# Graph aggregation and experts: edges sorted in five chunks instead of four, gate products behind the first expert tile

### What does this kernel compute?

```python
msg = edge_val[:, None] * feat_in[edge_col]            # 50,000 gathered rows
aggr = jax.ops.segment_sum(msg, edge_row, num_segments=3125)
aggr = aggr + (1.0 + eps) * feat_in
h = jnp.maximum(aggr @ W1 + b1, 0.0) @ W2 + b2         # then relu and a normalisation
x = x + h_normalised
...
top_p, top_idx = jax.lax.top_k(softmax(xt @ Wr + br), 2)
h = gelu(einsum('end,edh->enh', xe, W1) + b1)          # 8 experts, 256 -> 1024 -> 256
y = einsum('enh,ehd->end', h, W2) + b2
out = x + weighted sum of the two chosen experts' rows
```

### What does the change do?

The chunks are 48, 72, 80, 88 and 103 columns. In the steps this is 72, 96, 104, 112 and 128, so 512, where it was 104, 128, 128 and 128, so 488. In the expert stage, TensorE computes the gate products after the first tile's `up`, not ahead of the first `turn`; VectorE converts the last weights right after the slots, then builds two of five batches of gate one-hots, splits the first two tiles, and builds the other three. The gate one-hots have new homes in memory, and the load of the b2 table waits for the first two tiles' transposes.

```diff
-    CH = (80, 104, 104, EC - 288)
+    CH = (48, 72, 80, 88, EC - 288)
...
-        slot_gt = RA[:, XR * D:XR * D + RC * 3 * FT // 2].bitcast(BF16).rearrange("p (h k n c) -> p h k n c", k=3, n=FT, c=2)
+        GTF = SCH * 3 * FT // 2
+        gt_homes = [RB[:, at + GTF * c:at + GTF * (c + 1)] for c in range(3)]
+        assert at + 3 * GTF <= NT * D
+        gt_homes += [RA[:, 4 * P * 8 + GTF * c:4 * P * 8 + GTF * (c + 1)] for c in range(RC // SCH - 3)]
...
             sp.wait_ge(w_done, len(CONV) + 2 * len(LATE))
+            sp.wait_ge(ft_mm, 2 + 2)
             sp.dma_start(b2_tab, b2.rearrange("e d -> (e d)").partition_broadcast(P)).then_inc(b2_in, 16)
...
-            for c in range(RC):
-                if c % SCH == 0:
-                    pe.wait_ge(slot_gate_built, c // SCH + 1)
-                m = mm(bank[5][:, 0:3 * FT], slot_lo[:, c // 2, :, c % 2],
-                       slot_gt[:, c // 2, :, :, c % 2].rearrange("p k n -> p (k n)"), start=c == 0, stop=c == RC - 1)
-            m.then_inc(gates_mm, 1)
...
             turn(1, 1, 1)
             ex = experts(0)
             up(0, 0, ex[0])
+            for c in range(RC):
+                if c % SCH == 0:
+                    pe.wait_ge(slot_gate_built, c // SCH + 1)
+                m = mm(bank[5][:, 0:3 * FT], slot_lo[:, c // 2, :, c % 2],
+                       slot_gt[c // SCH][:, c % SCH // 2, :, :, c % 2].rearrange("p k n -> p (k n)"),
+                       start=c == 0, stop=c == RC - 1)
+            m.then_inc(gates_mm, 1)
             turn(2, 2, 1)
             up(1, 1, ex[1])
...
             dve.nop().then_inc(slots_ready, 1)
-            for c in range(RC // SCH):
-                (four one-hot operations, as gate_hots below)
-            dve.wait_ge(gates_mm, 1)
-            (slot_gate from the products, as gates below)
             for j in range(2):
                 late(2 * len(LATE) - 2 + j)
+            def gate_hots(c): ...
+            def gates(): ...
...
+            for c in range(2):
+                gate_hots(c)
             x_low(0, 0)
             x_low(1, 1)
+            for c in range(2, RC // SCH):
+                gate_hots(c)
+            gates()
             h_parts(0, 0)
```

More of the change, by code:

```diff
@@ L313, in moe_gnn_program @@
         assert at + RC * FT <= NT * D
-        slot_gt = RA[:, XR * D:XR * D + RC * 3 * FT // 2].bitcast(BF16).rearrange("p (h k n c) -> p h k n c", k=3, n=FT, c=2)
+        GTF = SCH * 3 * FT // 2
+        gt_homes = [RB[:, at + GTF * c:at + GTF * (c + 1)] for c in range(3)]
+        assert at + 3 * GTF <= NT * D
+        gt_homes += [RA[:, 4 * P * 8 + GTF * c:4 * P * 8 + GTF * (c + 1)] for c in range(RC // SCH - 3)]
+        slot_gt = [home.bitcast(BF16).rearrange("p (h k n c) -> p h k n c", k=3, n=FT, c=2) for home in gt_homes]
         rep_b = biasT[:, :].bitcast(BF16).rearrange("p (n c) -> p n c", c=2)
@@ L1860, in _, with gate_hots, gates @@
             dve.nop().then_inc(slots_ready, 1)
-            for c in range(RC // SCH):
[L1862 to L1867, removed]
-            dve.wait_ge(gates_mm, 1)
[L1869 to L1873, removed]
             for j in range(2):
                 late(2 * len(LATE) - 2 + j)
+            def gate_hots(c):
+                gt = slot_gt[c]
+                link(dve.tensor_tensor(gt[:, :, 0, :, :], number(FT), per(hi_b, c, FT), ALU.is_equal))
+                dve.tensor_tensor(gt[:, :, 1, :, :], gt[:, :, 0, :, :], per(gate_2, c, FT), ALU.mult)
+                dve.tensor_tensor(gt[:, :, 2, :, :], gt[:, :, 0, :, :], per(gate_3, c, FT), ALU.mult)
+                dve.tensor_tensor(gt[:, :, 0, :, :], gt[:, :, 0, :, :], per(gate_1, c, FT), ALU.mult
+                                  ).then_inc(slot_gate_built, 1)
+            def gates():
+                dve.wait_ge(gates_mm, 1)
+                link(dve.tensor_scalar(slot_gate[:, :], bank[5][:, 0:FT], 1.0 / WSCALE, None, ALU.mult))
+                for k in (1, 2):
+                    link(dve.scalar_tensor_tensor(out=slot_gate[:, :], in0=bank[5][:, k * FT:(k + 1) * FT], scalar=1.0 / WSCALE,
+                                                  in1=slot_gate[:, :], op0=ALU.mult, op1=ALU.add))
+                dve.nop().then_inc(gates_ready, 1)
             def x_low(t, q):
```

### Where does the old version spend its time?

One profiled execution on the slowest core, in us unless ns is written; L12 is line 12 of the kernel. 1 busy time (PEld: TensorE's weight loads), 2 busy tenths in 40 slices (PEclk: granted clock), 3 DMA queues, 4 the chain that ended last, 5 costly groups with the idle time before them and its releaser, 6 DMA issues.

```text
span 1231.6 us, 26263 instructions
## 1 busy us (share of the span) xinstructions
PE 879.1 (71%) x6929; PEld 616.0 (50%) x6930; DVE 756.2 (61%) x1719; ACT 521.1 (42%) x1648; POOL 660.3 (54%) x668
## 2 busy tenths in 40 slices
PE   2384287557576466655579968884489999999994
PEld 1031043234233233323358747764377887887883
DVE  4665179666776556666466674996845555555553
ACT  7983168105453036640011004653045555555552
POOL 3845666564665666666666655441124445454542
PEclk9985589867788768896665579995599999999998
DMA  4114322224232333323344323552022232323231
GB/s 127 64 49 129 98 77 78 79 87 100 85 85 79 87 87 89 90 84 88 123 152 154 118 93 97 167 161 87 18 59 46 43 51 44 50 43 48 46 47 22
DMA packets 59615, 102.51 MB, mean 83 GB/s; under 512 B 10298, under 2 KB 43048, under 8 KB 59400
## 3 DMA queue, kind: packets, MB, share of 16 engines
q0 software_dynamic: 29520, 65.96, 22.1%
q1 hardware_dynamic: 30008, 35.55, 9.1%
HBM read 84.27 MB, written 17.20 MB: 82 GB/s over the span
## 4 chain that ended last, share of the span: by engine, by line
PE 52%; DVE 20%; issue 11%; another core or an unknown queue 5%; ACT 4%; DVEq 3%; DMA 2%; POOL 1%; SPq 1%; POOLq 0%; ACTq 0%
PE bank L1062 8%; PE bank L900 5%; PE bank L898 5%; PE bank L861 4%; PE bank L1048 4%; PE bank L1050 4%; PE bank L1049 4%; DVE RA L1619 4%; PE bank L899 4%; PE bank L911 3%; PE bank L1064 3%; DVE Wall L1619 3%; DVEq L1610 2%; DVE RB L1604 2%
## 5 line engine op out<-in xcount | busy, mean ns | idle before, releaser
L735 POOL DMA_INDIRECT Wall<-xl_d,gbuf x391 | 393.0, 1005 | 244.6 <-SPq L604 127.0
L1149 ACT ACTIVATE Wall<-Wall 128x128 f32<-128x128 f16 (+1 forms) x782 | 229.9, 384 | 266.8 <-DVE Wall L1537 167.7
L898 PE MATMUL bank<-Wall,RB 128*128 x488 | 166.3, 341 | 150.6 <-DVE Wall L1619 91.4
L1619 DVE TENSOR_TENSOR RA<-RA,bank 128x256 f32 x244 | 101.9, 418 | 210.3 <-PE bank L900 93.9
L789 POOL DMA_INDIRECT out_dram<-RA,slot_tok x56 | 100.9, 1801 | 163.3 <-ACT RA L1266 144.5
L1260 ACT ACTIVATE RA<-bank,b1T 128x128 f32<-128x128 f32 x448 | 127.7, 368 | 122.0 <-PE bank L1050 122.0
L1048 PE MATMUL bank<-RA,Wall 128*128 128x128 f16 x896 | 175.2, 220 | 3.4 <-DVE RA L1881 3.4
L1049 PE MATMUL bank<-RA,Wall 128*128 128x128 f16 x896 | 175.1, 220 | 0.0
L1050 PE MATMUL bank<-RA,Wall 128*128 128x128 f16 x896 | 175.1, 220 | 0.0
L1062 PE MATMUL bank<-Wall,RA 128*128 x448 | 169.1, 379 | 2.6 <-DVE RA L1888 0.9
L899 PE MATMUL bank<-Wall,RB 128*128 x488 | 166.6, 341 | 4.9 <-issue 4.9
(11 more groups left out here) (331 smaller groups left out, 1519.6 us busy)
## 6 DMA issues: line engine op xcount, KB each, us to landing
stage<-in_L_ffn_W SPq DMA_DIRECT2D x10, 1024.0 KB
Wall<-xl_d,gbuf POOLq DMA_INDIRECT x391
Wall<-in_L_ffn_W SPq DMA_DIRECT2D x6, 1024.0 KB, 6.6
Wall<-in_x SPq DMA_DIRECT2D x4, 640.0 KB, 7.0
xl_d<-Wall SPq DMA_DIRECT2D x4, 640.0 KB
out_dram<-RB SPq DMA_DIRECT2D x4, 640.0 KB
xn_d<-RA SPq DMA_DIRECT2D x4, 640.0 KB
RB<-in_x SPq DMA_DIRECT2D x1, 1792.0 KB
```

Source lines behind the costliest of these rows:

```text
L735: pool.indirect_dma_start(out=ring[:, t % RING * 2 * D:(t % RING + 1) * 2 * D], out_offset=None, in_=xl_d, in_offset=bass.IndirectOffsetOn ...
L898: mm(o, high, ring[:, bass.ds(at, D)], start=True, stop=False)
L1149: last = act.activation(hi_word[:, n % SR, k * S:(k + 1) * S], hi_hot[:, n // HB % 2, n % HB // 2, 0:S, n % 2], ACT.Copy, scale=pay[k][:, ...
L1619: dve.tensor_tensor(a, a, agg_out(n), ALU.add).then_inc(agg_added, 1)
```

### How fast was the old version?

| | |
|---|---|
| median of 3 runs | 1236.48 us (1233.38 to 1237.67) |
| the profiled execution, its own time | 1233.39 us |
| its span | 1231.6 us |
| TensorE / VectorE / ScalarE / GpSimd busy | 71% / 61% / 42% / 54% |
| mean granted TensorE clock | 0.82 of full speed |
| first gather of edge rows issued | 103.09 us |
| first product of the experts | 896.05 us |

### What did the forecast say?

The step loop, not GpSimd's issue, was taken to limit the aggregation. Its terms summed to -18 + 18 + 5 - 5 = 0 and the experts gave -3 us: 1236.5 - 3 = 1233.5 us, range 1217 to 1251.

### Faster or slower?

Slower: a run takes 2.1% more time than it did.

The change makes the kernel slower: 1261.05 us (median of 8 runs, 1258.56 to 1265.17) against 1235.66 us (median of 8, 1233.38 to 1239.40), a ratio of 1.0207 with a 95% interval of 1.0187 to 1.0227. That is 25 us more, where 2 to 3 us less was forecast. The profiled execution took 1258.53 us, with a span of 1256.8 us; before it was 1233.39 and 1231.6 us.

The account below looks back on a forecast made before the run.

Parts of the forecast that it names:

- The first gather comes 18 us earlier: First sort: chunk 0 shrinks from 80 to 48 columns at ScalarE's 0.55 us each, so gathers start about 18 us earlier.
- What is gained at the first gather is still there at the end: Sort and aggregation: the sum counts the first gather's 18 us earlier start in full, as -18 us.
- 24 more steps cost 18 us: Aggregation loop: a fifth chunk raises the steps from 488 to 512, and the 24 added steps cost 18 us.
- 5 us come back from the refilling ring: Aggregation, at a chunk's end: a tail without gathers lets the ring of tiles refill, taking 5 us back.
- The price of 0.76 us a step: Aggregation loop: one step costs a product triple and an addition, 0.34 + 0.42 = 0.76 us.
- A fifth ranking costs about 5 us: Ranking for the added chunk: some 5 us more of small VectorE work.
- Sorting more columns within the loop cancels against narrower products: Sorting in the loop: 32 more columns, but matched against 96 to 128 steps in place of 128 throughout, which cancels.
- The experts gain 3 us: Expert stage: first product 6 us earlier, gate products of about 4.7 us between two tiles; in all -3 us.
- The earlier rise of the clock: Expert stage: some gain called likely from a clock that rises earlier, included in the -3 us.
- The way to the other side: Ranking squeezed into 48 steps: TensorE and VectorE wait at hand-overs, a step costs 1.3 us, 1250 us; slower overall given 0.36.

### Why was the prediction wrong?

**The main cause.** A fifth chunk adds work and waiting to the aggregation's loop, and the shorter first chunk, which was to pay for that, gives nothing back. From the first addition to the last the loop grew from 630.6 to 666.7 us, 36.1 us. With a fifth chunk alone, the first one left at 80 columns, it took 653.5 us, 22.9 us more, and the kernel took 1259.6 us, a ratio of 1.0213 (1.0196 to 1.0230): 25.5 of the 28.4 us that the five chunks of the change cost without the experts' part. Of the 22.9 us, 24 empty steps added to the old kernel account for 13.2 us. The shorter first chunk brings the first addition 9.0 us forward, to 106.1 us, and makes the loop 13.2 us longer still (666.7 - 653.5), so it takes back more than it gave. In sum -9.0 + 22.9 + 13.2 = +27.1 us at the last addition; the experts' 3 us go off that, and the router stage adds 1.

Step by step, as the prediction put them:

- *The first gather comes 18 us earlier, since ScalarE paces the first sort at 0.55 us a column.* Wrong in size: 8.7 us. The pace of ScalarE held (0.5 us a column), but with 48 columns VectorE became the one that is waited for. ScalarE's idle time behind VectorE rose from 5.6 to 15.6 us, as the second chunk's ranking has to be done while 48 columns are sorted, and not 80. The row of 54 activations in a chain had shown who was the limit with 80 columns, not with 48.
- *What is gained at the first gather is still there at the end.* This is the step that failed. The chain of waits showed that the first gather followed from the first sort. It did not show that the end follows from the first gather. The loop did start 9.0 us earlier, and was still 6.6 us ahead at the tenth addition. At the twentieth it was 1.4 us behind: these ten additions took 19.6 us in place of 11.6, with 16.1 us of VectorE's work in them in place of 8.4. At the 72nd it stood at 236.6 us, where it was 236.8. What the short first chunk no longer sorts ahead of the loop has to be sorted and ranked within it. Of two kernels with five chunks, the one that began to add 10.5 us earlier ended its additions 2.8 us later. With the third chunk's ranking spread wide, the early one (first addition at 105.9 us) and the late one (116.3 us) ended them together, at 769.8 us in the profiled executions.
- *24 more steps cost 18 us, and 5 us come back from the refilling ring.* The size came out: 24 steps without work cost 17.1 us where they stood, 0.71 us each, and the loop as a whole grew by 13.2 us. The price of 0.76 us a step was luck in part. It took 0.34 us for a product triple, but that is the mean of one product, line 898; in the page of the kernel before, the other two of the triple have rows of their own:

```profile
L899 PE MATMUL bank<-Wall,RB 128*128 x488 | 166.6, 341 | 4.9 <-issue 4.9
L900 PE MATMUL bank<-Wall,RB 128*128 x488 | 166.1, 340 | 3.5 <-issue 3.5
```

- *A fifth ranking costs about 5 us.* Mis-sized, as far as the runs can tell: 9.7 us with its hand-over and all else that a fifth chunk brings, the difference of the loop with a real fifth chunk and with 24 empty steps. It is known to some 3 us only.
- *Sorting more columns within the loop cancels against narrower products.* For ScalarE the busy time in the loop rose by 9.4 us, to 210 of 667 us, far from full. For VectorE it doesn't cancel. It has 32.5 us more to do in the loop, and only 21.4 us of this with a first chunk of 80. So 11 us of VectorE's work that used to stand ahead of the first addition, or was not there, now stands in the loop. The columns are not spread evenly either: the second chunk's 72 are sorted in the first 26 steps, where 104 had 58.
- *The experts gain 3 us.* Right in size: the new order alone measured 1231.25 us, ratio 0.9975 (0.9958 to 0.9991), with a first product 6.4 us earlier and 4.0 us of gate products put between two tiles. The earlier rise of the clock that it also hoped for isn't seen: the granted clock was 0.50 in the first 3 us of these products.
- *The way to the other side: a squeezed ranking makes the engines wait for each other, 1250 us.* The direction came about, but not by this mechanism in the loop. With that ranking spread wide the first 72 steps took 127.2 us in place of 129.9; with it squeezed in a kernel that had it wide, 121.2 us in place of 117.8. It is worth some 3 us over these steps. In the first sort, ahead of the loop, waits of this kind did cost: they are the 15.6 us above.

For the aggregation the prediction had set 18 - 5 + 5 = 18 us for the fifth chunk against -18 for the early start. Measured, the first is 22.9 us and the second -9.0 + 13.2 = +4.2 us. So 5 us of the miss lie in the first, and 22 in the second.

How the Trainium skill bears on it: its page "Perfetto Trace Analysis", section "Identifying the Most-Contended Engine", has one look for the bottleneck by the highest occupancy, that is busy share; for TensorE it goes by how much of the peak is used and by the busy share of the weight loads, and not by that of the products. Here, before, the loop has VectorE busy for 400, GpSimd for 403 and TensorE's weight loads for 252 of 630.6 us. VectorE and GpSimd are level, and neither is full. The same page of the Trainium skill, section "Optimization Strategy", says to look for the gaps of an engine and for the semaphore that ends them. This case's trace agrees in the first sort: ScalarE's gaps of 5.87, 7.37 and 2.36 us, each ended by VectorE, show where half of the forecast 18 us went.

### What carries over to other kernels?

Before counting an earlier start as a gain, ask what the stage that it feeds now has to do itself, and look for the lead further on: here it was 9.0 us at the first addition, 6.6 at the tenth and gone at the twentieth. Cutting a woven pipeline into more chunks costs each chunk's fixed part (here 24 steps, one ranking and a hand-over, 22.9 us in all), and it also shrinks the work that each chunk's preparation can hide behind. Two changes that come together should be priced apart: here one gained 3 us and the other lost 28.

### What did the runs show of the hardware?

**A run of gathers and the engines beside it.** The first additions go far below the pace of the later ones while gathers are issued back to back, one in 1.25 us. VectorE's timeline before, additions 5 and 7 of the loop and their idle time:

```profile
141.20 0.42 DVE L1619 TENSOR_TENSOR RA<-RA,bank 128x256 f32 x1 [13.87 <-issue]
...
156.15 0.42 DVE L1619 TENSOR_TENSOR RA<-RA,bank 128x256 f32 x1 [13.71 <-remote]
```

After, one such wait is VectorE's longest:

```profile
145.02 0.42 DVE L1625 TENSOR_TENSOR RA<-RA,bank 128x256 f32 x1 [29.11 <-remote]
```

The first 10 additions took 45.7 us before (115.1 to 160.8) and 48.1 us after (106.1 to 154.2), and in both kernels the idle stretch ends shortly after the burst of gathers does: the burst's last gather starts at 149.8 us before and at 138.8 us after, and VectorE's idle time ends at 156.15 and 145.02 us, 6.3 us behind it each time. In the profiled executions of the six other kernels it is 6.3 to 6.7 us. TensorE too then mostly runs single instructions with 1 to 3 us between them, and with no other engine as the releaser. What holds the engines in that time isn't shown by these traces, and no run was made for it. It comes with the burst in both kernels, so it delays an early start as much as a late one. A shorter run of gathers, at the start of the second chunk, has a pause of 7.69 us behind it as well (the row at 213.59 us above).

**A memset on GpSimd and an operation on VectorE.** In the first sort after, one small operation of the ranking took 4.15 us, and it ended when GpSimd's memset did:

```profile
69.80 5.64 POOL L733 MEMSET RA<- 128x6656 f32 x1
71.33 4.15 DVE L1359 TENSOR_SCALAR Wall<-Wall 25x72 int32<-25x72 f32 x1
```

With the chunks alone the same operation began at 75.43 us, after the memset's end, and took 0.25 us. With a first chunk of 80 columns it began at 74.84 us and took 1.80 us, to the end of its memset (70.96 + 5.64 us). The first gather came at 94.12 us with the chunks alone and at 94.37 us after, so this is not what set its time.
